# The first two weight columns of a transformer block, loaded from ScalarE's queue in place of SyncE's

### What is the reference?

```python
def _layernorm(x, axis=-1, eps=1e-05):
    m = jnp.mean(x, axis=axis, keepdims=True)
    v = jnp.var(x, axis=axis, keepdims=True)
    return (x - m) / jnp.sqrt(v + eps)

# attention: 32 heads of 16, causal, rotary, plus attention over 10 adapter rows
qkv = jnp.einsum('btc,oc->bto', x, w_attn)      # x is already normalized
q, k, v = jnp.split(qkv, 3, axis=-1)
...
x = x + _layernorm(attention(_layernorm(x)))
x = x + _layernorm(ffn(_layernorm(x)))          # silu(x Wg) * (x Wu), Wd
```

### Which lines change?

The two dma_start calls for weight columns 0 and 1 leave SyncE's program, where they stood between x tiles 3 and 4, and become the first two instructions of ScalarE's program, ahead of its wait for the constants and its first activation. Sizes, addresses and semaphores stay; everything behind them on SyncE moves up in its order.

```diff
@@ block.sync
             for t in range(TT):
                 load_x(t)
-            load_wqk(0)
-            load_wqk(1)
             sp.dma_start(extra_raw[:], extras).then_inc(extras_in, 16)
             for t in range(TT, SLOTS):
                 load_x(t)
@@ block.scalar
+            for i in range(2):
+                act.dma_start(wqk_raw[:, i], wqk[:, i]).then_inc(wqk_in[i], 16)
             act.wait_ge(const, 4)
             zeros = over(idle[0:KROWS].rearrange("p (s q) -> p s q", s=2), ZERO[2] - ZERO[1], 2)
             act.activation(q_op[:, :, ZERO[1]:ZERO[2]], zeros, ACT.Copy).then_inc(q_zero, 1)
```

### What does the profiler show before the change?

How to read it: one execution, slowest core, us unless ns; L and a number is a source line. 1 busy time by engine, 2 the same in 40 slices (tenths; PEclk the granted TensorE clock), 3 DMA queues, 4 the chain that set the end, 5 groups by cost and what they waited for, 6 DMA issues and landing times.

```text
span 237.4 us, 4188 instructions; the slowest of 8 cores (232.4 to 237.4 us)
## 1 busy us (share of the span) xinstructions
PE 218.3 (92%) x1600; PEld 160.3 (68%) x1600; DVE 153.5 (65%) x246; ACT 118.5 (50%) x193; POOL 74.8 (32%) x83
## 2 busy tenths in 40 slices
PE   5689999997999999999999999999996789999991
PEld 1368888665877775566666666456746689999980
DVE  7676698474789458687987898351474834524435
ACT  6577661122112336968785666678366336421122
POOL 8736897074000001118204411121125850500002
PEclk9979999999999999999999999999999979999998
DMA  6999375969978530355232100430199600000002
GB/s 146 284 334 311 117 199 178 230 196 180 245 263 233 166 152 2 69 201 200 81 124 89 50 0 4 133 129 9 26 333 305 269 0 0 3 0 0 4 0 88
DMA packets 13696, 31.78 MB, mean 134 GB/s; under 512 B 2184, under 2 KB 5448, under 8 KB 13548
## 3 DMA queue, kind: packets, MB, share of 16 engines
q1 hardware_dynamic: 13676, 31.50, 44.5%
HBM read 25.47 MB, written 5.90 MB: 132 GB/s over the span
## 4 chain that ended last, share of the span: by engine, by line
PE 73%; DVE 9%; ACT 5%; DMA 5%; issue 3%; POOL 3%; SPq 0%; POOLq 0%; DVEq 0%; ACTq 0%
PE ps_gu L1163 13%; PE ps_m L1008 10%; PE ps_s L1039 9%; PE ps_y L1068 9%; PE ps_t L952 8%; PE ps_qk L942 8%; PE ps_d L1172 5%; ACT prob L636 3%; DMA k_parts<-part_l 3%; PE ps_m L1120 3%; DMA xs<-in_x 2%; DVE w_l L815 2%; PE ps_m L1011 2%; DVE rope_t L694 2%; PE ps_m L1019 1%
## 5 line engine op out<-in xcount | busy, mean ns | idle before, releaser
L636 ACT ACTIVATE prob<-ps_s 128x512 f32<-128x512 f32 x96 | 51.3, 603 | 20.9 <-PE ps_s L1039 20.9
L777 DVE TENSOR_REDUCE neg<-ps_m 128x1 f32<-128x1024 f32 x32 | 38.7, 1220 | 12.7 <-PE ps_m L1011 12.4
L507 POOL TENSOR_SCALAR_AFFINE_SELECT prob<-prob 128x512 f32<-128x512 f32 x16 | 10.3, 641 | 92.4 <-ACT prob L636 92.4
L1039 PE MATMUL ps_s<-q_op,k_op 128*128 128x256 f32 (+1 forms) x128 | 34.8, 372 | 1.8 <-ACT prob L636 1.7
L1008 PE MATMUL ps_m<-k_op,q_op 128*128 128x512 f32 x96 | 32.5, 412 | 1.6 <-issue 1.1
L1039 PEld LDWEIGHTS ps_s<-q_op,k_op 128*128 128x128 f32 x128 | 19.2, 191 | 7.0 <-ACT prob L636 4.6
L1068 PE MATMUL ps_y<-prob,v 128*17 128x128 f32 (+1 forms) x480 | 23.9, 324 | 0.0
L774 DVE TENSOR_REDUCE neg<-ps_m 128x2 f32<-128x1024 f32 x16 | 19.6, 1225 | 5.6 <-PE ps_m L1011 5.6
L1008 PEld LDWEIGHTS ps_m<-k_op,q_op 128*128 128x128 f32 x96 | 17.7, 190 | 5.7 <-DVE neg L777 2.2
L449 POOL TENSOR_TENSOR w_l<-w_raw,w_h 128x1536 fp32r<-128x1536 f32 x5 | 17.6, 3536 | 12.2 <-ACT w_h L553 9.4
L895 DVE TENSOR_TENSOR hf<-sl,ps_gu 128x256 f32<-128x256 f32 x11 | 4.6, 420 | 20.9 <-PE ps_gu L1163 20.9
(11 more groups left out here) (161 smaller groups left out, 446.8 us busy)
## 6 DMA issues: line engine op xcount, KB each, us to landing
w_raw<-in_w_ffn SPq DMA_DIRECT2D x11, 768.0 KB, 7.7
k_op<-k_parts SPq DMA_DIRECT2D x24, 256.0 KB, 4.2
xs<-in_x SPq DMA_DIRECT2D x8, 256.0 KB, 6.9
wqk_raw<-in_wqk SPq DMA_DIRECT2D x4, 512.0 KB, 10.3
k_parts<-part_h SPq DMA_DIRECT2D x4, 512.0 KB, 5.1
k_parts<-part_l SPq DMA_DIRECT2D x4, 512.0 KB, 6.5
q_op<-q_parts SPq DMA_DIRECT2D x12, 128.0 KB, 3.8
table<-in_tables SPq DMA_DIRECT2D x1, 1024.0 KB, 11.8
```

The lines of the kernel that those rows point to most:

```text
L636: act.activation(prob[:, w % NPROB, pair], ps_s[:, (y - 1) % NS], ACT.Exp, scale=D ** -0.5).then_inc(s_exp, 1)
L777: nc.vector.tensor_reduce(neg[:, n % 2, which, pair, 1:2], ps_m[:, e % 2].rearrange("p b n -> p (b n)"), axis=AX.X, op=ALU.max, negate=Tru ...
L1039: last = nc.tensor.matmul(to, k_op[n % NBUF][:, pair, j * P:(j + 1) * P], q_op[:, :, PAIRS * n + pair, lo:QW], start=True, stop=True)
```

### How long did it take before?

| what | before |
|---|---|
| time, median of 3 runs (lowest to highest) | 241.25 us (240.66 to 241.65) |
| the profiled execution's own time | 239.15 us |
| its span on the slowest core (all cores 232.4 to 237.4) | 237.4 us |
| TensorE matmul busy, share of the span | 218.3 us, 92% |
| VectorE / ScalarE / GpSimd busy | 153.5 / 118.5 / 74.8 us |
| chain that ended last, shares | TensorE 73%, VectorE 9%, ScalarE 5%, DMA 5%, issue 3%, GpSimd 3% |

### What happened to the run time?

Change in run time: +1.5%.

The changed kernel takes 244.68 us (median of 4 runs, 244.29 to 245.33) beside 241.28 us before: a ratio of 1.0147, 95% interval 1.0108 to 1.0186. Run again beside other executions of the kernel before, it took 244.38 us and 1.0206 times as long (1.0160 to 1.0252). Times and ratios in this document leave out the few executions in which the cores of one die ran at a lower clock. It is slower by 1.5 to 2%, some 3.4 to 5 us.

The account below looks back on a forecast made before the run. The prediction took the kernel's start to be bound by waiting for x tiles 2 and 3 on full DMA engines. Projections about 1.1 us later, or a little more, gave 241.25 + 1.3 = 242.55 us; predicted 242.5, range 240.9 to 244.0 us.

Parts of the forecast that it names:

- the chain begins with an x transfer: Start of kernel: waits begin with x tile 2, issued 1.71 us, landed 6.72 us, and reach the projections at 13.13 us.
- whatever delays tile 2 or 3 delays all that follows: From x tiles 2 and 3 through statistics, GpSimd, ScalarE and transposes to the projections, after which TensorE never pauses.
- company for them: On the DMA engines, 1 MB of weights in a second queue shares the x tiles' microseconds; projections start about 1.1 us later.
- The way I gave for the other side: Early loads: x keeps its pace or the dip goes, tile 2's wait of under 1 us vanishes; end about 240.6 us.
- a dip in the transfers at 4.5 us: DMA rate before the change falls to 50 GB/s at 4.5 us; two queues might avoid it.
- The sum: Projections start about 1.1 us later, a little more if weights get the larger share: 241.25 + 1.3 = 242.55 us.
- near 8.9 us: Landing of x tile 3 once 2 MB has moved, about 1.1 us after 7.8 us, when VectorE was ready.
- had nearly all landed by tile 2's time: Before the change, x tiles 0 to 3 (1 MB), ahead of the weights in one queue; 1.13 MB moved by 6.75 us.
- A little more if weights get the larger share: Projections' start: later than the 1.1 us delay if the DMA engines serve the weights more than x.
- Weight column 0 is not what anyone waits for: VectorE casts the column at 9.04 us only because tile 3's statistics come first; earlier landing shortens nothing on the chain.

### Why was the prediction wrong?

The main cause is this: 1 MB of weights is moved before x tile 3 has landed, and the first projections wait for tile 3. On the slowest core tile 3 landed at 12.0 us with the change, in place of 7.8. Over the cores its statistics began at a median 12.55 us in place of 7.80, and the projections at 17.79 us in place of 12.83. With the same weights between the x tiles on SyncE alone, without ScalarE's queue, the statistics began at a median 12.39 us and the kernel took 1.0187 times the time of before, against 1.0206 for the change beside it. With half of the weights there, they began at 10.39 us. With the weights issued only after tile 3 had landed, they began at 8.14 us (and the kernel was slower still, at 246.81 us, since it then waited for the weights: column 0 landed near 18 us on the slowest core).

What was right: slower, and by what way. I said that the chain begins with an x transfer, that whatever delays tile 2 or 3 delays all that follows, and that a second queue's weights would be company for them. The runs show that. The way I gave for the other side was that x keeps its pace, or that two queues avoid a dip in the transfers at 4.5 us. X did not keep its pace: tile 0 was first used at 7.91 us in place of 4.05 on the slowest cores. The dip stayed on the slowest core (39 GB/s from 4.5 to 5.6 us) and went on four others (242 to 268 GB/s), and still all eight cores had moved less by 7.8 us than in the kernel before.

What failed is the size: 242.55 us and a range up to 244.0, where 244.68 was measured. The sum had the projections start 1.1 to 1.3 us later; they started 4.5 us later on the slowest core. The step is the landing of tile 3, forecast "near 8.9 us" and measured near 12.0 us. I took it to land when 2 MB had moved, and then extended the fast last stretch, 408 GB/s, to that mark.

- The count was not kept alike on both sides. Before the change tile 2 landed with 1.13 MB moved, though only 0.79 MB stood up to its end in the queue, and tile 3, with 1.05 MB up to its end, landed at 7.8 us with 1.55 MB moved. That tiles 0 to 3 "had nearly all landed by tile 2's time", 6.7 us, was a wrong reading. A landing came 0.3 to 0.5 MB behind its own count. I kept that lag for the kernel before and dropped it for the one after. After the change tile 3 landed with 2.6 MB moved (267 GB/s from 2.25 to 12.0 us), which is the 1.55 MB of before and the 1.05 MB of weights.
- The rate was too high. From 2.25 to 10.40 us the engines moved 2.1 MB, 258 GB/s on average with the dip in it. By that rate another 1.05 MB costs 4.1 us (an estimate from those stretches); measured on the slowest cores were 4.2 us for the landing of tile 3, and 4.6 us for the start of its statistics, 12.43 against 7.80 us, as VectorE came to it only after the late tiles 1 and 2.
- "A little more if weights get the larger share" was the right doubt, at the wrong place. With the weights in transfers of the x tiles' size, tiles 0 and 1 were used 1.7 and 2.5 us earlier by the medians, tile 3 only 0.4 us earlier, and the time did not fall (1.0234 of before). Only the last tile counts, and in these runs it came behind nearly all bytes whatever the turns.

"Weight column 0 is not what anyone waits for" was read from the slowest core and was wrong for four of the other seven. On core 5 of the kernel before, the timeline has:

```profile
11.80 0.69 DVE L707 CAST wqk_h<-wqk_raw 128x1024 fp32r<-128x1024 f32 x1 [2.78 <-DMA wqk_raw<-in_wqk]
...
12.55 1.35 PE L942 MATMUL ps_qk<-xT_h,wqk_h 128*128 128x512 f32 x4 [0.97 <-DVE wqk_h L707]
```

VectorE on cores 0, 3, 5 and 6 waited for that column, until 10.93 to 11.80 us, and on three of them (3, 5 and 6) the first projection waited for the column's high part. Yet these four began their projections before the others, at 11.8 to 12.6 against 13.1 to 13.5 us. So these traces don't show that an earlier column wins anything even there: on the four cores with the early column GpSimd's work for tile 3 took about 1 us longer (last section).

I had left out TensorE's clock. On the slowest core it ran at 0.50, the level of 1.2 GHz, from 13 to 23 us, where the kernel before had it at that level only from 14 to 17 us. TensorE had stood nearly idle between its idle matmuls (14 that only keep it busy at the start), over at 7.6 us, and the projections at 17.67 us. With 42 of them the clock stayed at 1.00 and the first 36 projections took 9.16 us in place of 10.99, but they still began at 17.38 us. The time stayed at 1.0201 of before, so the clock is not the main part of the 3.4 us; a smaller part these runs don't exclude.

The Trainium skill says in "DMA: Bandwidth & Descriptors", section "Issuing engines are not separate DMA queues", that transfers started by different engines run on the same 16 DMA engines and interleave, and that a second issuer saves only the time of issuing. The traces agree: two queues moved 148 to 241 GB/s on the eight cores from 2.25 to 7.8 us, where one queue had moved 205 to 280, and the order on one queue gave the time of the order on two.

### What carries over to other kernels?

The DMA engines were full here, and moving a load to another engine's queue did not add a path: it took the load out of the order in which one queue kept it, and put it in front of what is waited for. Price such a move by the bytes that then come ahead of the last transfer that the chain needs, at the average rate of the whole stretch, with the same count on both sides. And before calling a load idle, look at the cores that are not the slowest: here VectorE waited for it on half of them.

### What was unexpected of the hardware?

GpSimd's two tiny operations for tile 3 (128x1), the inverse deviation and the shift, took longer where VectorE was busy with the column beside them. On core 0 before, while VectorE waited for the column, they took 0.55 and 0.27 us:

```profile
8.98 0.55 POOL L443 TENSOR_TENSOR rstd<-veps,minus_half 128x1 f32<-128x1 f32 x1 [0.23 <-DVE veps L676]
...
9.64 0.27 POOL L445 TENSOR_SCALAR shift<-meanvar,rstd 128x1 f32<-128x1 f32 x1
```

On the same core after the change, beside VectorE's cast and subtraction of the column, they took 0.92 and 0.89 us:

```profile
13.60 0.92 POOL L441 TENSOR_TENSOR rstd<-veps,minus_half 128x1 f32<-128x1 f32 x1
...
14.15 1.23 DVE L709 TENSOR_TENSOR wqk_l<-wqk_raw,wqk_h 128x1024 fp32r<-128x1024 f32 x1
...
14.63 0.89 POOL L443 TENSOR_SCALAR shift<-meanvar,rstd 128x1 f32<-128x1 f32 x1
```

Before the change the four cores on which VectorE waited for the column had 0.55 and 0.26 to 0.27 us, and the other four 0.77 to 0.92 and 0.89 to 1.25 us. After it all eight have 0.92 and 0.88 to 0.89 us. An early column brings this meeting to every core, about 1 us on the chain for those that had escaped it. That the one causes the other is read from these traces only; no run isolates it.
